# A round of matmul, state and routing work in a new order, with two normalisations, a cast and a bias moved to ScalarE

**Profiler page.** How to read it: one execution, slowest core, us unless ns; L and a number is a source line. 1 busy time by engine, 2 the same in 40 slices (tenths; PEclk the granted TensorE clock), 3 DMA queues, 4 the chain that set the end, 5 groups by cost and what they waited for, 6 DMA issues and landing times. The chain is left out here.

```text
span 790.7 us, 11952 instructions
## 1 busy us (share of the span) xinstructions
PE 615.0 (78%) x3241; PEld 440.8 (56%) x3242; DVE 551.9 (70%) x1306; ACT 318.1 (40%) x577; POOL 437.6 (55%) x500
## 2 busy tenths in 40 slices
PE   3037875989798789878887986999959799999930
PEld 1024652766476567646656754776746566666620
DVE  5856669786796888789788868877855534444438
ACT  3405624444263544335453524442521154545510
POOL 5723536741962585186349517746665147667644
PEclk9558989898998999989899989999986889999975
DMA  7100000000000000000000000310010022222246
GB/s 237 34 0 0 29 1 0 28 1 1 11 18 1 0 25 5 1 4 25 1 2 21 7 1 1 134 55 12 28 45 1 0 59 76 79 72 80 61 130 197
DMA packets 31682, 29.33 MB, mean 37 GB/s; under 512 B 6784, under 2 KB 28674, under 8 KB 31249
## 3 DMA queue, kind: packets, MB, share of 16 engines
q1 hardware_dynamic: 27024, 19.66, 8.6%
q0 software_dynamic: 4608, 9.07, 3.4%
HBM read 17.49 MB, written 11.75 MB: 37 GB/s over the span
## 5 line engine op out<-in xcount | busy, mean ns | idle before, releaser
L442 PE MATMUL bank<-uT_hi,wc 128*128 128x512 f32 x384 | 118.4, 457 | 21.2 <-DVE w_in L953 11.6
L1650 POOL TENSOR_TENSOR seg<-adt_hi,cst 128x512 fp32r<-128x512 f32 x64 | 67.1, 1048 | 93.9 <-PE bank L493 93.8
L1450 ACT ACTIVATE bank<-bank 128x512 f32<-128x512 f32 x64 | 37.4, 585 | 195.6 <-PE bank L493 195.4
L442 PEld LDWEIGHTS bank<-uT_hi,wc 128*128 128x128 f32 x384 | 80.7, 216 | 46.8 <-DVE w_in L953 12.7
L1758 POOL DMA_INDIRECT pairs<-zs,to_row x72 | 71.5, 993 | 27.5 <-issue 25.8
L1745 POOL DMA_INDIRECT slots<-xr,slot x64 | 68.0, 1063 | 17.4 <-issue 16.2
L735 PE MATMUL bank<-work,xnT 128*128 x144 | 75.4, 606 | 0.0
L1242 DVE TENSOR_TENSOR xqr<-magic,bank 128x256 f32<-128x256 f32 x72 | 30.3, 421 | 62.0 <-ACT magic L1554 60.0
L1650 POOL TENSOR_TENSOR seg<-adt_lo,cst 128x512 fp32r<-128x512 f32 x64 | 70.6, 1103 | 0.0
L493 PE MATMUL bank<-seg,masks 128*128 128x512 f32 x128 | 52.7, 494 | 4.6 <-POOL seg L1650 4.6
L1620 POOL TENSOR_TENSOR xqr<-xqs,magic 128x512 f32<-128x512 f32 x8 | 16.6, 2070 | 71.0 <-DVE magic L847 71.0
(11 more groups left out here) (229 smaller groups left out, 1473.8 us busy)
## 6 DMA issues: line engine op xcount, KB each, us to landing
xe<-slots SPq DMA_DIRECT2D x72, 66.0 KB, 1.9
wc<-pairs SPq DMA_DIRECT2D x6, 512.0 KB, 7.0
x_all<-in_x SPq DMA_DIRECT2D x8, 256.0 KB, 5.5
work<-in_w SPq DMA_DIRECT2D x1, 2048.0 KB, 7.8
out<-x_all SPq DMA_DIRECT2D x8, 256.0 KB, 2.8
front<-in_conv_w SPq DMA_DIRECT2D x1, 1536.0 KB, 8.0
pairs<-zs,to_row POOLq DMA_INDIRECT x72, 2.4
slots<-xr,slot POOLq DMA_INDIRECT x64
```

The costliest lines, as they stand in the source:

```text
L442: mm = nc.tensor.matmul(ps[:], one, u[:, first + k:first + k + S], start=(part == 0 and k == 0), stop=(part == 2 and k == len(w) - 1))
L1450: act(seg_ps[:], seg_ps[:], ACT.Exp).then_inc(dec_r, 1)
L1650: g.tensor_tensor(seg[:, u % 2, part, :, :], steps[:, c, d * HEADS:(d + 1) * HEADS].unsqueeze(2).to_broadcast([P, HEADS, P]), cst[:, (UPTO ...
```

**Old kernel.**

| what | before |
| --- | --- |
| median of 3 executions | 791.57 us (789.43 to 792.23) |
| the profiled execution's own time | 792.57 us |
| span in the profile | 790.7 us |
| TensorE matmul busy | 615.0 us (78%) |
| TensorE weight load busy | 440.8 us (56%) |
| VectorE busy | 551.9 us (70%) |
| ScalarE busy | 318.1 us (40%) |
| GpSimd busy | 437.6 us (55%) |
| 200 to 260 us: TensorE, VectorE, ScalarE, GpSimd busy | 50.29, 47.78, 23.03, 36.71 of 60 us |
| 320 to 380 us: the same | 52.63, 50.19, 28.54, 34.15 of 60 us |
| 600 to 790 us (experts, sums): the same | 149.56, 94.39, 67.55, 106.25 of 190 us |

**Task.**

```python
# sublayer 0, recurrence: f, i, h are products of the normalised x (128 x 128 weights)
diff = softplus(-f_pre) - softplus(-i_pre)
log_f, log_i = -softplus(diff), -softplus(-diff)
h = exp(parallel_scan_log(log_f, log_i + log_g(h_pre)))
# sublayer 0, FP8 branch: quantise the normalised x, multiply, rescale, add the bias
x_q = (x.astype(bf16).astype(f32) / s_in).astype(float8_e4m3fn)
y = (dot(x_q, k_q) * (s_in * s_k)).astype(bf16) + bias
# sublayer 1: projection, causal convolution of 4 taps, silu, then per direction
Y_diag = einsum('bcln,bcsn,bhcls,bcshp->bclhp', C, B, Lmat, x)
states = einsum('bcln,bhcl,bclhp->bchpn', B, decay_states, x)
Y_off = einsum('bcln,bchpn,bhcl->bclhp', C, states, exp(A_cs))
# then skip term, silu(z) gate, RMS norm, output projection
# expert sublayer: logits = u @ gate_w, top 2 of 8, silu(u w1) * (u w3), w2, weighted sum
```

**Patch.** The calls in the four `round_` functions stand in a new order: on TensorE, each pair of jobs on the two ring banks (convolutions 0 and 1, skip products, convolutions 2 and 3, transposes, convolutions 4 and 5, convolutions 6 and 7) is followed by a chunk unit. `norm_apply` moves from VectorE to ScalarE, as x * rstd + offset, and GpSimd makes the offset -mean * rstd in two more operations. ScalarE writes the bf16 copy of the transposed input from PSUM and adds the bias to the FP8 product. On ScalarE each pair of convolutions now has a table load of the exponentials behind it, four in a round where there were three. VectorE takes the steps and logits ahead of the first inputs of the next scan.

```diff
@@ -370,6 +374,8 @@
                 if g == 0 and l > 0:
                     pe.wait_ge(lg_r, l)
                     pe.wait_ge(dt_v, 7 * l + 1)
+                if g == 1:
+                    pe.wait_ge(xq_r, l + 1)
                 if g == 2:
                     pe.wait_ge(pre_r, 3 * l + 1)
                 nc.tensor.matmul(ps[:], wg[:, g, :], xnT[:], start=True, stop=True).then_inc(pre_mm, 1)
...
@@ -606,11 +612,11 @@
                     mx_clear(n, 0)
                     mx_clear(n, 1)
                     mx_within(n, 0)
+                if conv:
+                    mx_conv(c, 1)
                 if l0:
                     l0_gates(l, 2)
 
-                if conv:
-                    mx_conv(c, 1)
                 if units:
                     mx_unit(n, 1)
                     mx_segments(n, 2)
@@ -619,74 +625,67 @@
                     mx_squares(n - 1)
                 if conv:
                     route_ranks(c)
+                    mx_skip(c, 0)
+                    mx_skip(c, 1)
 
                 if units:
                     mx_unit(n, 2)
                     mx_segments(n, 3)
-                if conv:
-                    mx_skip(c, 0)
-                    mx_skip(c, 1)
-                if units:
                     mx_within(n, 2)
                 if gate:
                     mx_project(n - 1)
+                if conv:
+                    mx_conv(c, 2)
+                    mx_conv(c, 3)
                 if l0:
                     l0_ffn(l)
-                if conv:
-                    mx_conv(c, 2)
 
                 if units:
                     mx_unit(n, 3)
                     mx_segments(n, 4)
-                if conv:
-                    mx_conv(c, 3)
-                if units:
                     mx_within(n, 3)
                     mx_shift(n, 2)
+                if conv:
+                    mx_timemajor(c, 0)
+                    mx_timemajor(c, 1)
 
                 if units:
                     mx_unit(n, 4)
                     mx_segments(n, 5)
-                if conv:
-                    mx_timemajor(c, 0)
-                    mx_timemajor(c, 1)
-                    mx_sums(c)
-                if units:
                     mx_within(n, 4)
                     mx_shift(n, 3)
                 if conv:
                     mx_conv(c, 4)
-                if l0:
-                    l0_back(l)
+                    mx_conv(c, 5)
+                    mx_sums(c)
                 if n == B - 1:
                     route_totals()
 
                 if units:
                     mx_unit(n, 5)
                     mx_segments(n, 6)
-                if conv:
-                    mx_conv(c, 5)
-                if units:
                     mx_within(n, 5)
                     mx_shift(n, 4)
-
+                if l0:
+                    l0_back(l)
                 if conv:
                     mx_conv(c, 6)
                     mx_conv(c, 7)
+
                 if units:
                     mx_unit(n, 6)
                     mx_segments(n, 7)
-                if l0:
-                    l0_u(l)
-                if units:
                     mx_within(n, 6)
                     mx_shift(n, 5)
-
-                if units:
-                    mx_unit(n, 7)
                 if conv:
                     mx_timemajor(c, 2)
                     mx_timemajor(c, 3)
+                if l0:
+                    l0_u(l)
+
+                if units:
+                    mx_unit(n, 7)
+                if conv:
                     mx_segments(c, 0)
                 if units:
                     mx_within(n, 7)
...
@@ -800,28 +799,17 @@
 
                 if half == 1:
                     v.wait_ge(x1_r, b + 1)
+                if b + half > 0:
+                    v.wait_ge(bag, 8 * b + 4 * half)
                     v.memset(carrier[:], 0.0)
                 for j in range(NT):
                     v.bn_stats(st[:, j, :], x_all[:, bass.ds(b * NT + j, 1), :]).then_inc(bst, 1)
                 if half == 1 or not (isinstance(b, int) and b == 0):
-                    v.wait_ge(rs, 2 * b + half)
+                    v.wait_ge(rs, 3 * (2 * b + half))
                 v.wait_ge(bst, 8 * b + 4 * half + 4)
                 v.memset(carrier[:], 0.0)
                 for j in range(NT):
                     v.bn_aggr(mv[:, j, :], st[:, j, :]).then_inc(bag, 1)
-
-            def norm_apply(b, half):
-                v.wait_ge(rs, 2 * b + half + 1)
-                if not (isinstance(b, int) and b == 0):
-                    if half == 1:
-                        v.wait_ge(tr2, b)
-                        v.wait_ge(scattered, 16 * NT * TOP * b)
-                    else:
-                        v.wait_ge(tr1, b)
-                for j in range(NT):
-                    row = x_all[:, bass.ds(b * NT + j, 1), :].rearrange("p a d -> p (a d)")
-                    v.tensor_scalar(xn[:, j, :] if half == 0 else xr[:, j, 0:D], row, mv[:, j, 0:1], rstd[:, j:j + 1],
-                                    ALU.subtract, ALU.mult).then_inc((xn_r, xn2_r)[half], 1)
 
             def l0_clamps(b):
                 v.wait_ge(pre_r, 3 * b + 2)
@@ -831,19 +819,16 @@
 
             def l0_quantise(b):
 
-                v.wait_ge(xnT_r, b + 1)
+                v.wait_ge(xq_r, b + 1)
                 if not (isinstance(b, int) and b == 0):
                     v.wait_ge(q_p, 2 * b)
-                v.tensor_copy(xq16[:], xnT[:]).then_inc(q_v, 1)
-                v.wait_ge(q_v, 5 * b + 1)
-
                 v.tensor_scalar(xqs[:], xq16[:], inv_hi[:, 0:1], None, ALU.mult).then_inc(q_v, 1)
-                v.wait_ge(q_v, 5 * b + 2)
+                v.wait_ge(q_v, 4 * b + 1)
                 v.scalar_tensor_tensor(xqs[:], xq16[:], inv_lo[:, 0:1], xqs[:], ALU.mult, ALU.add).then_inc(q_v, 1)
-                v.wait_ge(q_v, 5 * b + 3)
+                v.wait_ge(q_v, 4 * b + 2)
                 v.tensor_scalar(magic[:].bitcast(U32), xqs[:].bitcast(U32), 0x7F800000, None,
                                 ALU.bitwise_and).then_inc(q_v, 1)
-                v.wait_ge(q_v, 5 * b + 4)
+                v.wait_ge(q_v, 4 * b + 3)
                 v.tensor_scalar(magic[:], magic[:], FP8_MIN, FP8_MAGIC, ALU.max, ALU.mult).then_inc(q_v, 1)
 
             def l0_softplus(b):
@@ -869,8 +854,6 @@
                 if not (isinstance(b, int) and b == 0):
                     v.wait_ge(trh, b)
                 v.tensor_tensor_scan(hT, lgt[:, 0, :], val, 1.0, ALU.mult, ALU.add).then_inc(h_r, 1)
-                v.wait_ge(y_r, b + 1)
-                v.tensor_scalar(y16b[:], y16[:], b8[:, 0:1], None, ALU.add).then_inc(yb_r, 1)
                 v.wait_ge(h_r, b + 1)
                 v.wait_ge(yb_r, b + 1)
                 v.tensor_tensor(hT, hT, y16b[:], ALU.add).then_inc(hy_r, 1)
...
@@ -1032,42 +1015,43 @@
                     mx_state(n, 0)
                     ahead(1)
                     mx_decay(n, 1)
-                if conv:
-                    route_picks(c)
-
                 if l0:
                     l0_clamps(l)
+
                 if units:
                     mx_state(n, 1)
                     ahead(2)
+                if conv:
+                    route_picks(c)
+                if units:
                     mx_decay(n, 2)
                 if gate:
                     mx_mean(n - 1)
                 if l0:
                     l0_quantise(l)
 
-                if l0:
-                    l0_softplus(l)
                 if units:
                     mx_carried(n, 2)
                     mx_state(n, 2)
-                    ahead(3)
                 if conv:
                     route_slots(c)
-                if units:
-                    mx_decay(n, 3)
-                if conv:
                     mx_skip(c, 0)
                     mx_skip(c, 1)
+                ahead(3)
+                if units:
+                    mx_decay(n, 3)
+                if l0:
+                    l0_softplus(l)
+                if conv:
                     mx_dt(c)
 
-                if l0:
-                    l0_gatelogs(l)
                 if units:
                     mx_carried(n, 3)
                     mx_state(n, 3)
                     ahead(4)
                     mx_decay(n, 4)
+                if l0:
+                    l0_gatelogs(l)
                 if gate:
                     mx_finish(n - 1)
                 if conv:
@@ -1075,13 +1059,13 @@
                     mx_neighbours(c, 1)
                     mx_rates(c)
 
-                if l0:
-                    l0_recur(l)
                 if units:
                     mx_carried(n, 4)
                     mx_state(n, 4)
                     ahead(5)
                     mx_decay(n, 5)
+                if l0:
+                    l0_recur(l)
                 if n == B - 1:
                     plan_padding()
 
@@ -1089,41 +1073,36 @@
                     mx_carried(n, 5)
                     mx_state(n, 5)
                     ahead(6)
+                    mx_decay(n, 6)
```

(126 more changed lines are left out.)

**Predicted.** No engine was a roof alone: TensorE busy 50.29 of 60 us per round, VectorE 47.78. Waits of 8 us removed less 5 new gave 3 us net, times seven rounds 21: 791.6 - 21 = 771 us, range 753 to 790.

**Outcome.** Run time went up by 0.66%.

The changed kernel takes 796.14 us in the median of five executions (795.6 to 797.74), the kernel before 791.51 us in the same comparison (789.43 to 792.23). The ratio is 1.0066, with a 95% interval of 1.0048 to 1.0084: 0.66% slower, where 771 us, 2.6% faster, was forecast. The profiled execution of the changed kernel has a span of 794.0 us, against 790.7 us.

The account below looks back on a forecast made before the run.

Parts of the forecast that it names:

- 3 us net, times seven rounds: Whole kernel: 8 us of waits removed less 5 us of new ones per round, times seven, saves 21 us.
- seven rounds carry the whole load: Whole kernel: the repeated round, about 70 us long, was counted seven times with its full load.
- Waits removed: TensorE's waits for logits, routing positions, skip and xs: 10.6 us per round, of which eight were expected to go.
- New waits: Per round, 3 us behind the later transpose back and 2 us for the ranks, set against the saving.
- the ranks: Routing ranks, whose picks now start later on VectorE: 2 us of new waits per round.
- the chain behind the transpose back: Residual, statistics, GpSimd's three operations and ScalarE's application before the transpose of u: 3 us of new waits per round.
- The relief of VectorE: Both applications off VectorE, 6.2 us per round, besides a cast and a bias: no direct saving, but earlier answers.
- ScalarE's price: Eight small activations per round at 0.3 us each, 2.4 us, plus a fourth table load of 1.28 us and its return, mostly hidden.
- The strongest way to the other side: Residual to u, logits, next gates become one serial line: 9 to 10 us new waits per round, 800 us; slower: chance 0.13.

**Why the prediction was wrong.**

**The main cause.** The new order gains in the six full rounds and loses the gain in the first and the last round that prepare a scan. A round is counted here from the end of the last Gram product of one round to that of the next. Read from the timelines, rounds 1 to 6 fall from 70.66 to 68.35 us each, 13.9 us together; the stretch up to the end of round 0 grows by 10.45 us (102.10 to 112.55) and round 7 by 6.87 us (59.81 to 66.68). The sum is +3.3 us on the span. It is shown by the run that kept the change and gave only rounds 0 and 7 their old order: 781.37 us, ratio to before 0.9878 (0.9845 to 0.991), against 796.14 us with the new order in all rounds.

**The step that failed** is the multiplication: "3 us net, times seven rounds", with "seven rounds carry the whole load". The 3 us came from waits between 200 and 500 us, where every round has all parts. The forecast doesn't say which seven were meant: only rounds 1 to 6 have units, convolutions and sublayer 0 together. A seventh can only be round 0, without chunk units, or round 7, without sublayer 0, and each of them became longer; what was not counted was put at nothing without a reason. In round 0 there is no unit to put behind a pair of bank jobs, and what is left of the new order is that some steps stand later than they did. Round 7 has units, but its length is set by a chain that the new order starts later.

**What those steps were in round 0.** VectorE had made the 14 small routing operations of the picks (3.1 us together) while it waited for ScalarE; the change put them behind the clamps, which themselves wait. TensorE then waited 4.3 us for the picks and 3.6 us for the skip eviction, where it had waited 3.9 us for xs (the evicted convolutions 0 and 1) and 0.9 us for the skip. Even so convolution 2 started only 0.3 us later than before, but the round had begun 1.8 us earlier. Next, the FP8 product stood behind two convolutions, so on ScalarE its eviction, the bias and the third exponential stood ahead of the eviction of the transposed xs (xtm), and convolution 4 waited 3.95 us, where it had not waited. Behind the waits for the skip and for xtm TensorE ran on the lower clock level for a while: granted 0.50 during convolution 4, which took 5.29 us instead of 2.89, and 0.62 during convolution 2, which took 4.45 us instead of 2.89. These two stretches cost 4.0 us of the 10.45. Putting only the picks back in the two end rounds gave 789.35 us (ratio 0.9976, 0.9956 to 0.9995), with 3.9 us less in round 0 and 2.0 us less in round 7. With the FP8 product, the recurrence's steps and the totals put back as well, convolution 4 started 5.4 us earlier and the kernel took 787.23 us. Of the 3.4 us by which round 0 was then still longer than in its old order, the later start of convolution 4 is 1.1 us, and the last Gram products, at a granted clock of 0.50 instead of 1.00, are 1.7. With the recurrence's steps alone put back in round 0, and the totals in round 7, round 0 stayed as long as it was (113.46 us up to its end): the belief, held after the first traces, that round 0 is as long as the recurrence fell with that run. Its transpose back came 4.6 us earlier, and the normalisation behind it still waited in ScalarE's order for the evictions of z and a table load.

**What it was in round 7.** That round is as long as a chain: product of the expert totals, plan on VectorE, eight scatters on GpSimd of some 1.26 us each, next segments. The plan started 45.9 us into the round instead of 39.2, since TensorE first waits 2.7 us for the picks, which it had not done, then 1.0 us for the positions and 0.8 us for the skip, and since convolution 5 (2.8 us) now stands ahead of the totals as convolution 4 does; from there on both kernels take 20.7 and 20.6 us. With the totals ahead of convolution 4 (and the recurrence's steps put back in round 0) the round took 64.2 us instead of 66.7; with the picks early too, 63.8; with the whole old order 60.5. The last 3.3 us are bounded by that run and not assigned to one move. They don't lie ahead of the product of the totals, which then came 2.5 us earlier in the round than in the old order. Yet the first scatter came 2.6 us later: VectorE got to the plan 0.8 us later, and its first operation took 1.99 us instead of 0.19.

**Waits removed: eight of 10.6 us per full round were to go.** 6.4 went. The logits (3.0 us per round) and xs (1.9) went whole, the positions lost 1.1, but the skip lost only 0.4 of its 3.4. Its two evictions stand behind nine small routing operations on VectorE, as before, and the last three of them, on 4 and 8 columns, take 1.07, 0.96 and 0.96 us in a full round beside GpSimd's additions, against 0.17 us each in round 7. The 2.5 us that they take too long are nearly a whole wait (2.7 us at the longest). A unit of TensorE between skip products and next convolution doesn't shorten them. In round 7, where they are short, TensorE waits 0.8 us for the skip. That the wait of a full round would fall about as far without them is an estimate from these rows and was not tried.

**New waits: 5 us per round were put in.** 5.2 came: picks 1.9, xr 1.5, xtm 1.2, xnT 0.6. The size was right and the list was not: the ranks had been given 2 us, which is right (the picks), the chain behind the transpose back 3, of which xr shows 1.5, and xtm and xnT were not foreseen. These waits make 1.2 us net. TensorE's idle time fell by more, from 12.15 to 10.12 us per round, the rest being waits that neither list names, and its work fell by 0.3 us; that makes the 2.31 us that the rounds show. The forecast of 3 us net for a full round was thus 0.7 us too high, in the right direction, and as near as that in part by luck.

**The relief of VectorE** was called "no direct saving", and by the median it is none. With the transfer alone, in the old order, the kernel took 795.68 us (1.0001 to 1.0066 of before), though four of its ten executions took 788 to 791 us, and the one traced has 69.74 us for a full round. But the forecast did not see how much the new order depends on it. With the order alone, and the applications on VectorE behind decay 6 and 7, the kernel took 831.4 us and a full round 73.7: TensorE was idle 12.2 us of it and worked 61.6 us at a mean clock of 0.91, where it works 58.2 us at 0.94 with both. For that kernel the applications had to stand somewhere in VectorE's order; one place was tried, and another might cost less.

**ScalarE's price** was put at 0.3 us for one application; one has a mean of 0.48 to 0.49 us, and four in a row take 1.65 us. Eight are 3.0 us per round instead of 2.4. By the Trainium skill ("ScalarE: Activation LUTs", What ACT_TABLE_LOAD costs) a fixed part and one more for each pointer operand come on top of the columns, which for 128 columns with pointers as scale and bias gives an estimate of about 0.48 us; the trace agrees. In the full rounds, where ScalarE is busy a little over half of the time, what the difference cost is not shown; the waits for ScalarE's xr, xtm and xnT grew by 3.3 us per round together, and the applications are part of what stands ahead of them.

**The strongest way to the other side**, the chain from the residual to the next gates as one serial line with 9 to 10 us of new waits in each round, did not happen: TensorE's wait for xr (the normalised rows of the transpose to u) is 2.2 us at most from 200 to 500 us, and that for the logits is gone. The time came out slower for a reason that was not among those named.

**What to carry to other kernels.**

A software pipeline has rounds at both ends that lack some of its parts, and an order tuned on the full rounds moves steps there with nothing to cover them. Before a gain per round is multiplied, count which rounds have the parts it rests on, and look at the first and the last ones in the timeline by themselves: here the same change is worth -2.3 us in a full round and +10 and +7 us in two others, and giving those two the old order made a 0.7% loss a 1.2% gain. Work that fills a wait (here 14 small operations) is worth most where the wait is, and a wait of some us on TensorE has to be priced with the slower clock behind it. And before an order is blamed for a wait, look at how long the operations ahead of it take: three tiny ones ahead of the skip's evictions take 3.0 us here instead of 0.5.

**What the runs showed of the hardware.**

A tiny VectorE operation can take as long as GpSimd's work beside it. In a full round of the changed kernel these three, of 4 and 8 columns, stand ahead of the skip evictions:

```profile
277.15 1.07 DVE L1158 CAST slot<-posf 128x8 uint32<-128x8 f32 x1
278.25 0.96 DVE L1159 TENSOR_SCALAR xr<-xr 128x4 f32<-128x4 f32 x1
279.25 0.96 DVE L1160 COPY xr<-low 128x4 f32<-128x4 f32 x1
```

```profile
276.92 1.27 POOL L1637 TENSOR_TENSOR work<-work 128x512 f32<-128x512 f32 x1
278.15 2.03 POOL L1665 TENSOR_TENSOR nb<-xs 128x512 f32<-128x512 f32 x2
```

The first ends at 278.22 us, as GpSimd's addition does (278.19), and the last at 280.21, as the two behind it do (280.18). All three have one input. In round 7, where GpSimd doesn't add beside them, they take 0.17 us each. The kernel before has the same: 0.91, 0.96 and 0.96 us in a full round.

The low part of the step sizes, 128x32, takes 2.62 us:

```profile
366.26 2.62 DVE L901 TENSOR_TENSOR adt_lo<-adt,adt_hi 128x32 f32<-128x32 f32 x1
```

GpSimd ran three additions and products in a row from 366.22 to 368.83 us, and the operation ended with the last of them, at 368.88. In the kernel before, the same operation, where GpSimd was issuing a scatter, took 0.19 us at 362.52 us. By the Trainium skill ("GPSIMD Engine Reference", 1. Specifications) GpSimd shares its SBUF interfaces with VectorE and contends with VectorE instructions that have two SBUF inputs or run in a mode with two ports. The step sizes have two inputs, and the trace agrees; whether the three operations with one input ran in such a mode, no run shows. So a reordering also changes what small operations cost, by what runs beside them.
